# Two-layer graph attention kernel: splitting probabilities in place, y kept in SBUF, and h transposed by DMA instead of TensorE

**Trace summary.** The page is one execution under the profiler, slowest core; times in us unless marked ns, Lnnn a source line. Parts: engine busy times, 40 slices in busy tenths (PEclk is TensorE's granted clock), DMA queues, the critical chain, the costliest instruction groups (busy, mean ns, idle before and its releaser), DMA issues.

```text
span 1906.6 us, 23851 instructions
## 1 busy us (share of the span) xinstructions
PE 1826.3 (96%) x8710; PEld 869.6 (46%) x8710; DVE 987.5 (52%) x2067; ACT 660.2 (35%) x1062; POOL 70.4 (4%) x80
## 2 busy tenths in 40 slices
PE   6999969999999999999999999998879999999998
PEld 3444434444444444444444444444334444444444
DVE  7765445556655566666777778787872000000000
ACT  3322444444444454445444445453430000000000
POOL 0000000000000000000000000000000000000000
PEclk9999989999999999999999999999999999999999
DMA  5101366676677778888888989999999835454400
GB/s 187 46 22 50 94 157 170 171 186 178 176 190 204 177 177 199 211 208 212 219 213 230 224 226 244 249 241 268 283 218 223 215 87 129 105 132 105 110 17 22
DMA packets 542326, 322.78 MB, mean 169 GB/s; under 512 B 412176, under 2 KB 477200, under 8 KB 534032
## 3 DMA queue, kind: packets, MB, share of 16 engines
q1 hardware_dynamic: 542224, 321.46, 66.5%
HBM read 133.17 MB, written 87.56 MB: 116 GB/s over the span
## 4 chain that ended last, share of the span: by engine, by line
PE 70%; DMA 11%; DVE 7%; ACT 5%; issue 4%; SPq 3%; DVEq 0%; POOL 0%; ACTq 0%; POOLq 0%
PE banks L970 25%; PE banks L1095 23%; PE banks L1048 19%; DMA arena<-shared 9%; PE banks L976 3%; ACT probs L540 2%; DVE shared L656 2%; ACT shared L561 2%; SPq L326 1%; DMA scores_scratch<-scoresT_sb 1%; DVE probs L799 1%; DMA adj_scratch<-shared 1%; SPq L354 1%; DVE odd_half L788 1%; DVE probs L807 1%
## 5 line engine op out<-in xcount | busy, mean ns | idle before, releaser
L1048 PE MATMUL banks<-s_hi,arena 128*128 128x512 f16 x2048 | 634.1, 382 | 0.0
L1048 PE MATMUL banks<-s_lo,arena 128*128 128x512 f16 x1024 | 391.0, 382 | 0.0
L1048 PEld LDWEIGHTS banks<-s_hi,arena 128*128 128x128 f16 x2048 | 201.9, 99 | 235.9 <-issue 6.9
L561 ACT ACTIVATE shared<-probs 128x512 f16<-128x512 f32 x256 | 160.5, 627 | 368.9 <-DMA arena<-shared 358.7
L656 DVE SCALAR_TENSOR_TENSOR shared<-probs,shared 128x512 f16<-128x512 f32 x256 | 182.5, 715 | 200.2 <-ACT shared L561 198.8
L944 DVE TENSOR_TENSOR s_lo<-s_lo,probs 128x512 f32<-128x512 f32 x32 | 22.1, 692 | 403.6 <-ACT s_lo L625 391.0
L970 PE MATMUL banks<-gT_hi 128*128 128x512 f16 x576 | 219.3, 381 | 1.4 <-DVE s_lo L656 1.4
L970 PE MATMUL banks<-gT_lo,gT_hi 128*128 128x512 f16 x576 | 219.2, 381 | 0.0
L970 PE MATMUL banks<-gT_hi,gT_lo 128*128 128x512 f16 x576 | 219.1, 380 | 0.0
L1095 PE MATMUL banks<-gT_hi,arena 128*128 128x512 f16 x512 | 194.1, 379 | 0.0
L1095 PE MATMUL banks<-gT_hi,s_hi 128*128 128x512 f16 x512 | 194.1, 379 | 0.0
(11 more groups left out here) (88 smaller groups left out, 1600.6 us busy)
## 6 DMA issues: line engine op xcount, KB each, us to landing
arena<-in_adj SPq DMA_DIRECT2D x64, 1024.0 KB, 6.3
adj_scratch<-shared SPq DMA_DIRECT2D x128, 256.0 KB, 5.5
scores_scratch<-scoresT_sb SPq DMA_DIRECT2D x112, 256.0 KB, 2.3
probs<-scores_scratch SPq DMA_DIRECT2D x112, 256.0 KB, 3.6
arena<-in_x SPq DMA_DIRECT2D x8, 1024.0 KB, 5.5
x_sb<-in_x SPq DMA_DIRECT2D x32, 256.0 KB, 4.2
x_scratch<-x_sb SPq DMA_DIRECT2D x32, 256.0 KB, 5.7
probs<-x_scratch SPq DMA_DIRECT2D x8, 1024.0 KB, 6.1
```

The lines of the kernel that those rows point to most:

```text
L561: nc.scalar.activation(stage[:, n % STAGES, 0], probs[:, c * CW:(c + 1) * CW], ACT.Copy, scale=P_SCALE).then_inc(pT_hi_made, 1)
L1048: last = nc.tensor.matmul(att_ps[i % 2], pT[:, c, h, b, :], s[:, j, :], start=(j == 0 and m == 0), stop=(j == TILES - 1 and m == 2))
```

**Old kernel.**

| what | value |
|---|---|
| time, median of 3 runs | 1903.47 us (1900.23 to 1905.89) |
| profiled execution: time, span | 1908.44 us, 1906.6 us |
| TensorE matmul busy | 1826.3 us, 96% of the span |
| VectorE busy | 987.5 us, 52% |
| ScalarE busy | 660.2 us, 35% |
| DMA, mean share of 16 engines (hardware queue) | 66.5% |
| bytes moved | 322.78 MB in 542326 packets, 412176 of them under 512 B |
| chain of waits that ended last | PE 70%, DMA 11%, DVE 7%, ACT 5% |

**Reference program.**

```python
def layer0(x, adj, weight, bias, node_w, edge_w):
    node_att = softmax(x @ node_w, axis=0)
    h = x @ edge_w
    e = where(adj > 0, h @ h.T, -9e15)
    combined_att = node_att * softmax(e, axis=1)
    return adj * combined_att @ (x @ weight) + bias

def layer1(features, adj, weight):
    return relu((adj @ features) @ weight)

h = maximum(layernorm(x), 0);  x = x + layer0(h, adj, ...)
h = maximum(layernorm(x), 0);  x = x + layer1(h, adj, weight1)
```

**Modification.** In the second stage the product of probability and adj goes to a two-slot float32 buffer, and its halves are written in place of the chunk in the probability row (`halves` views `probs`). The DMA transposes read the halves there. The staging buffer and its wait on earlier transposes are gone; instead a chunk of the next row (masked out of PSUM or loaded from DRAM) waits for the transpose of that chunk of this row, and the loads stand two chunks later in the queue. h1 is split in natural layout, and one DMA transposes both halves into h1T; TensorE's four transposes and PSUM bank 6 are not used any more. y of tile i is formed one tile later and is evicted straight into columns of g whose scores are done, in a permuted order (`place`), so that the DRAM copy of y is gone. In the first stage h of groups 1 to 7 is split in natural layout too and transposed by four DMAs a group; group 0 keeps its transposes on TensorE. VectorE's order of small tasks in a tile is changed to fit. After the last tile the order is changed likewise.

```diff
+def product_at(i, c):
+    return i * CHUNKS + max(i - 2, 0) + c + (i >= 2 and c == CHUNKS - 1)
...
+def h1_at(i):
+    return product_at(i + 2, CHUNKS - 1) - 1
...
+def place(j):
+    return j % SUPER * CHUNKS + j // SUPER
...
         penalty = shared[:, 2048:4096].bitcast(bf16).rearrange("p (s n) -> p s n", s=2)
-        stage = shared[:, 4096:6144].rearrange("p (s h n) -> p s h n", s=STAGES, h=2)
+        product_sb = shared[:, 4096:6144].bitcast(f32).rearrange("p (s n) -> p s n", s=PRODUCTS)
+        halves = probs[:, :].bitcast(f16).rearrange("p (c h n) -> p c h n", c=CHUNKS, h=2)
...
+        h_hl = arena[:, 4].bitcast(f16).rearrange("p (t h d) -> p t h d", t=GT, h=2)
...
-            with sp.Fori(0, (GROUPS - 2) // 2) as s:
-                for half_ in range(2):
-                    g = s * 2 + half_
-                    sp.wait_ge(h_made, g * GT + GT)
-                    sp.dma_start(xg[:, half_], x_groups[bass.ds(g + 2, 1)].rearrange("o p t d -> (o p) t d")
-                                 ).then_inc(xg_in[half_], 16)
+            def transpose_h(g, slot, reused):
+                for t in range(GT):
+                    sp.wait_ge(h_lo_made, (g - 1) * GT + t + 1)
+                    if reused and t == 0:
+                        sp.wait_ge(s_done, (g - 1) * GT)
+                    sp.dma_start_transpose(hT[:, slot, :, :, t * P:(t + 1) * P].rearrange("p h k n -> p (h k) n"),
+                                           h_hl[:, t].rearrange("p h d -> p (h d)")).then_inc(hT_in[t], 16)
+            def load_xg(g, slot):
+                sp.wait_ge(h_made, (g - 1) * GT)
+                sp.dma_start(xg[:, slot], x_groups[g]).then_inc(xg_in[slot], 16)
+            load_xg(2, 0)
+            transpose_h(1, 1, False)
+            load_xg(3, 1)
+            for g in range(2, GROUPS - 2):
+                transpose_h(g, g % 2, True)
+                load_xg(g + 2, g % 2)
...
-                sp.wait_ge(pT_lo_made, (i - 1) * CHUNKS + c + 1)
+                sp.wait_ge(pT_in[c], i * 16)
...
                 sp.dma_start_transpose(pT[:, c].rearrange("p h b n -> p (h b) n"),
-                                       stage[:, n % STAGES].rearrange("p h n -> p (h n)")).then_inc(pT_in[c], 16)
+                                       halves[:, c].rearrange("p h n -> p (h n)")).then_inc(pT_in[c], 16)
+            def transpose_h1(i):
+                sp.wait_ge(h1_lo_made, i + 1)
+                wait_from(sp, y_done, i)
+                sp.dma_start_transpose(h1T[:, :, :, :].rearrange("p h k n -> p (h k) n"),
+                                       h1_hl[:, :, :].rearrange("p h d -> p (h d)")).then_inc(h1T_in, 16)
...
-            def store_y(i):
-                sp.wait_ge(y_lo_made, i + 1)
-                sp.dma_start(y_dram[i], y_out).then_inc(y_stored, 16)
...
-            def load_y_early(j):
-                for hl, to in ((0, y_hi), (1, y_lo)):
-                    sp.dma_start(to[:, j, :], y_dram[j, :, hl, :]).then_inc(y_in_early, 16)
...
                     store_x1(i - 2)
-                if i >= 3:
-                    store_y(i - 3)
-                if i == TILES - SUPER:
-                    sp.wait_ge(score_done, computed(TILES - SUPER, CHUNKS - 1))
-                    sp.wait_ge(y_stored, (TILES - CHUNKS) * 16)
...
                 for c in range(CHUNKS):
+                    if c == CHUNKS - 1 and i >= 2:
+                        transpose_h1(i - 2)
...
                         store_adj(i + 1, (c - 3) // 2)
-                    if i + 1 < TILES and c < (i + 1) // SUPER:
-                        load_scores(i + 1, c)
+                    if i + 1 < TILES and 2 <= c < 2 + (i + 1) // SUPER:
+                        load_scores(i + 1, c - 2)
...
-                    if i >= TILES - SUPER and c < CHUNKS - 1 and i < TILES - 1:
-                        load_y_early((i - (TILES - SUPER)) * CHUNKS + c)
+                if i + 1 < TILES:
+                    for c in range(CHUNKS - 2, (i + 1) // SUPER):
+                        load_scores(i + 1, c)
...
             load_adjT(0, 0, 0, adjT_in_first[0])
-            store_y(TILES - 3)
             load_adjT(0, 1, 0, adjT_in_first[1])
-            sp.wait_ge(score_done, computed(TILES - 1, CHUNKS - 1) + 1)
-            sp.wait_ge(y_stored, (TILES - 2) * 16)
-            for hl, to in ((0, y_hi), (1, y_lo)):
-                sp.dma_start(to[:, CHUNKS - 1:TILES - CHUNKS:CHUNKS, :],
-                             y_dram[CHUNKS - 1:TILES - CHUNKS:CHUNKS, :, hl, :].rearrange("j p d -> p j d")).then_inc(y_in_late, 16)
-                sp.dma_start(to[:, TILES - CHUNKS:TILES - 2, :],
-                             y_dram[TILES - CHUNKS:TILES - 2, :, hl, :].rearrange("j p d -> p j d")).then_inc(y_in_late, 16)
+            transpose_h1(TILES - 2)
...
+            def h_hi(g, t, slot):
+                act.wait_ge(h_made, g * GT + t + 1)
+                if not (isinstance(g, int) and g == 1):
+                    act.wait_ge(hT_in[t], (g - 1) * 16)
+                nc.scalar.activation(h_hl[:, t, 0], hg[:, slot, t], ACT.Relu).then_inc(h_hi_made, 1)
...
                     if ahead and not first:
-                        hT_hi(g + 1, m, 1 - slot)
+                        h_hi(g + 1, m, 1 - slot)
+                    if first and m >= 2:
+                        h_hi(1, 2 * m - 4, 1)
+                        h_hi(1, 2 * m - 3, 1)
...
                 act.wait_ge(probs_made, n + 1)
-                if n >= STAGES:
-                    act.wait_ge(pT_in[(n - STAGES) % CHUNKS], ((n - STAGES) // CHUNKS + 1) * 16)
-                nc.scalar.activation(stage[:, n % STAGES, 0], probs[:, c * CW:(c + 1) * CW], ACT.Copy,
+                nc.scalar.activation(halves[:, c, 0], product_sb[:, product_at(i, c) % PRODUCTS], ACT.Copy,
...
-            def h1T_hi_of(i):
-                act.wait_ge(h1T_done, i + 1)
-                nc.scalar.activation(h1T[:, 0].rearrange("p k n -> p (k n)"), h1T_ps, ACT.Relu).then_inc(h1T_hi_made, 1)
+            def h1_hi_of(i):
+                act.wait_ge(h1_made, i + 1)
+                wait_from(act, h1T_in, i * 16)
+                nc.scalar.activation(h1_hl[:, 0], product_sb[:, h1_at(i) % PRODUCTS], ACT.Relu).then_inc(h1_hi_made, 1)
...
                 act.wait_ge(y_done, i + 1)
-                nc.scalar.activation(y_out[:, 0] if i < TILES - 2 else y_hi[:, i], y_ps, ACT.Copy,
+                act.wait_ge(score_done, computed(i // SUPER * SUPER + SUPER - 1, CHUNKS - 1) + 1)
+                nc.scalar.activation(y_hi[:, place(i)], y_ps, ACT.Copy,
...
                 p_hi_of(i, 4)
-                if i >= 2:
-                    h1T_hi_of(i - 2)
+                if i >= 3:
+                    y_hi_of(i - 3)
...
                 p_hi_of(i, 6)
+                if i >= 2:
+                    h1_hi_of(i - 2)
...
+            def h_lo(g, t, slot):
+                dve.wait_ge(h_hi_made, (g - 1) * GT + t + 1)
+                nc.vector.scalar_tensor_tensor(out=h_hl[:, t, 1], in0=hg[:, slot, t], scalar=0.0, in1=h_hl[:, t, 0],
+                                               op0=ALU.max, op1=ALU.subtract).then_inc(h_lo_made, 1)
...
                     if ahead and not first:
-                        hT_lo(g + 1, m, 1 - slot)
+                        h_lo(g + 1, m, 1 - slot)
+                    if first and m >= 2:
+                        h_lo(1, 2 * m - 4, 1)
+                        h_lo(1, 2 * m - 3, 1)
...
                     dve.wait_ge(score_done, computed(i, c) + 1)
+                    wait_from(dve, pT_in[c], i * 16)
...
                 dve.wait_ge(exp_made, exp_count(i, c))
-                piece = probs[:, c * CW:(c + 1) * CW]
-                nc.vector.tensor_tensor(piece, piece, ring[n % RING][:, c % 4 * CW:(c % 4 + 1) * CW], ALU.mult).then_inc(probs_made, 1)
+                k = product_at(i, c)
+                if c == 0 and i >= 3:
+                    dve.wait_ge(h1_lo_made, i - 2)
+                elif c == CHUNKS - 1 and i >= 2:
+                    dve.wait_ge(pT_lo_made, i * CHUNKS + c)
+                else:
+                    wait_from(dve, pT_lo_made, i * CHUNKS + c - 1)
+                nc.vector.tensor_tensor(product_sb[:, k % PRODUCTS], probs[:, c * CW:(c + 1) * CW], ring[n % RING][:, c % 4 * CW:(c % 4 + 1) * CW], ALU.mult).then_inc(probs_made, 1)
...
                 dve.wait_ge(pT_hi_made, n + 1)
-                lo_of(stage[:, n % STAGES, 1], probs[:, c * CW:(c + 1) * CW], P_SCALE, stage[:, n % STAGES, 0], pT_lo_made)
+                lo_of(halves[:, c, 1], product_sb[:, product_at(i, c) % PRODUCTS], P_SCALE, halves[:, c, 0], pT_lo_made)
...
                 newton_step(STATS0 + i * TILE_STATS + 2, 1)
-                wait_from(dve, y_stored, min(i, TILES - 2) * 16)
-                nc.vector.tensor_scalar(h1_sb[:, :], x_sb[:, :], moments[:, 0, 0:1], rstd[:, 0:1],
+                dve.wait_ge(pT_lo_made, min((i + 2) * CHUNKS + CHUNKS - 2, TILES * CHUNKS))
```

(142 more changed lines are left out.)

7 lines of the change are left out of this document (removed).

**Estimate beforehand.** TensorE was taken to bound the first stage and the first two thirds of the tiles, idling only near the loop's end. Gains of 18 + 20 + 18 less 4 made 52 us, so 1903.5 becomes 1851 us, range 1832 to 1874.

**After the run.** The edit cost 7.0% of the run time.

The changed kernel takes 2036.34 us (median of four runs, 2031.91 to 2039.44) against 1904.01 us before. The ratio is 1.0696 with a 95% interval of 1.0668 to 1.0723: 7% slower, 132 us.

A forecast was written before the change was run, and what follows sets the result against it.

The forecast's parts named there:

- the 4 us charged for the later score loads: Late in the tile loop, score loads wait for a transpose to land, in a stretch with DMA share 0.99: 4 us lost.
- About 18 us: First stage: 112 of 128 transposes of h leave the full TensorE at 164 ns each, about 18 us won.
- About 20 us: Tile loop: 120 transposes of h1 leave TensorE at 164 ns each, about 20 us won.
- Two thirds of 28 us: Late in the tile loop: staging wait gone, y a tile later; two thirds of TensorE's roughly 28 us of waits, about 18 us.
- the first two terms: TensorE loses transposes of h in the first stage, about 18 us, and of h1 in the tile loop, about 20 us.
- the risk that late masks cost 4 us in each of the last 16 rows: Loads behind landing transposes delay masking in saturated DMA: 64 us over 16 tiles, about 1915 us; slower had chance 0.05.
- The last stage keeps its time: Last stage, after the tile loop: it does the same matmuls, so its time was to stay unchanged.

**Why the prediction was wrong.**

The forecast was 1851 us (1832 to 1874), 52 us faster; the kernel took 2036.3 us, 132 us more than before. The step that failed is the 4 us charged for the later score loads. The main cause of the 132 us is the place of these loads in the SyncE queue, together with VectorE's early masks. The change issues the load of a chunk two chunks later than before, while VectorE's in-order stream still masks that chunk of the next row ahead of a split of this row. With the loads moved one chunk forward and nothing else changed, the kernel took 1913.4 us instead of 2036.3 us; with the halves back in a staging buffer and each load right behind its transpose it took 1910.2 us, and 2054.6 us when the loads alone were moved two chunks back in that kernel. The reused buffer forces only the wait for the landed transpose, and that wait wasn't the cost: in the changed kernel the queue shows no wait for a landing ahead of a load.

The mechanism is a loop over three in-order streams. Before, the load of chunk c stood right behind the transpose of chunk c, and its mask stood ahead of the split of chunk c+3. In the changed kernel the load stands behind the transpose of chunk c+2, and the mask ahead of the split of chunk c+4. So the two chunks' work between load and mask must hold the issue, the landing (3.8 us at the median) and all that stands between in the queue. When it doesn't, the mask waits, the split behind it is late, the transpose of that split is late, and so is the load behind that transpose. The loop closes through TensorE too: a transpose needs its slot of pT, thus TensorE's products of the row before (the queue waited 36.4 us for these, against 1.7 before), and TensorE, in its own order, waits for ScalarE's copy of a score chunk that is masked after the row's loads (122.2 us of waiting in all, against 33.5 before). By this reading the row took 39 to 46 us however little TensorE had to do. Breaking the loop at VectorE, by masking nothing of the next row before all splits of this one, gave 1917.0 us with the queue untouched. A wait that VectorE's new order brought takes part: the load of x, between the transposes of chunks 4 and 5 in the queue, waits for h1, 136.0 us in all. Alone it doesn't bring the loss, as it stood at 111.0 us in the kernel with the staging buffer, which took 1910.2 us; and it fell to 3.3 us when the loads moved one chunk forward; what it adds was not separated. The Trainium skill, PSUM — Partial Sum Buffer, section Engine vs sequencer instructions, calls the queues of ScalarE, VectorE and GpSimd strict FIFO; the trace agrees, in that a split whose upper half ScalarE had finished at 1296.64 us starts only at 1302.84 us, after the mask that waited 4.17 us ahead of it.

Point by point:

- "About 18 us" from TensorE's transposes of h in the first stage, at 0.164 us each. The mechanism was right, the term was too large: row 0 comes 6.2 us sooner. A group of four row tiles in the steady stretch takes 21.18 us instead of 22.93, which is 0.109 us for each of 16 transposes, not the 0.164 us of busy time divided by count. What goes with an instruction is the distance between starts of the work around it, and here that was less than its share of busy time. The records below, of VectorE's variance in successive groups, are of the kernel before and then of the changed one. The start loses 2.5 us: the variance written at 62.59 us before comes at 65.11 us. TensorE waits 3.19 us there, in group 0, for VectorE's split of s, which now stands behind VectorE's splits of h for group 1, among other tasks.

```profile
108.44 0.17 DVE L684 TENSOR_SCALAR var_eps<-moments 128x4 f32<-128x4 f32 x1
131.37 0.17 DVE L684 TENSOR_SCALAR var_eps<-moments 128x4 f32<-128x4 f32 x1
```

```profile
107.46 0.17 DVE L706 TENSOR_SCALAR var_eps<-moments 128x4 f32<-128x4 f32 x1
128.64 0.17 DVE L706 TENSOR_SCALAR var_eps<-moments 128x4 f32<-128x4 f32 x1
```

- "About 20 us" from the transposes of h1, at the same price. Again right in kind: where TensorE is full, a row takes 44.1 us instead of 44.5 (0.11 us for each of four), about 13 us over 30 rows if it were full throughout. The changed kernel shows it only up to row 7, and then the loads hide it.

- "Two thirds of 28 us" from the late waits, because the staging wait goes. The staging wait did go, but no gain came of it. A kernel that left out the score loads needed 30 to 33 us a row late in the loop instead of 32 to 36, and 1849.7 us in all; that bounds what was there to win and doesn't price it, as the loads' traffic is gone too. That it lies next to the forecast of 1851 us is luck: the first two terms were too large, and before the change the loads were in the kernel. With the loads one chunk sooner the late rows took 33 to 38 us, and VectorE waited 66.3 us for loads in them, so even there the loads, and not staging, held the rows up.

- "I charge 4 us" for the loads. This is the step that failed. The prediction gave no working for the 4 us. It named the risk that late masks cost 4 us in each of the last 16 rows and bring 1915 us, but put it down to the landing of a transpose in a saturated stretch. It was neither: in the kernel without loads VectorE idled 2.3 us in all ahead of the masks that still waited for a landing, and in the changed kernel the DMA share of 1300 to 1470 us fell from 0.99 to 0.73. What had to be compared was the distance in program order from a load to its mask and from that mask back to the next load. The cost against the kernel before was 145 us over the 23 rows from 9 on, 6.3 us a row, and 7.4 us in each of the last 16; against the kernel without loads it was 187 us in all, in part because what the other terms won is hidden in the 145.

- "The last stage keeps its time": it did, about 494 us from the last row's maximum to the end both times (1906.6 less 1411.5, about 495, and 2036.3 less 1542.5, about 494).

What stays open: why the kernel with the staging buffer restored, which has the cheaper TensorE work, isn't faster than before (ratio 1.0029, 1.0012 to 1.0045). It gives its lead of 12 us back between rows 13 and 24, with ScalarE waiting 387.7 us for staging (358.7 before), one transpose more a row in the queue, and the queue waiting 111.0 us for h1 ahead of the load of x, which it didn't before; which of these does it was not separated. Nor was it tried, with the halves in place, to put the loads right behind their transpose.

**What to carry to other kernels.**

Where a buffer is reused in place, the next load must move behind the last reader; count how many of the consumer's in-order steps then lie between the issue of the load and its use, and whether the consumer's next step feeds that same queue. If it does, a step lost in distance can be paid in every turn of the loop, and moving the load forward or the consumer back by one step is worth trying first: here either gave back some 120 us. Price an instruction that leaves a full engine by the distance between starts around it, not by its busy time: here 0.109 us and not 0.164.

**What the runs showed of the hardware.**

A DMA transpose of two 128x512 halves held the SyncE queue for 1.24 us at the median, but for far longer right behind another one: the 21 that the changed kernel issued within 0.5 us of the transpose of h1, between 300 and 1430 us, held it for 3.5 to 5.7 us each. From 1000 to 1400 us a transpose of probabilities held it for 2.09 us on average in the changed kernel and for 1.54 us before. What stands behind is issued later by as much. This is not what cost the 132 us: in the kernel with no mask ahead of a split, which took 1917.0 us, the average was 2.19 us.

Where TensorE idled, its granted clock was lower: from 1300 to 1600 us, with TensorE busy 227.56 of 300 us, the mean was 0.87 of full speed, between the levels of 1.2 and 2.4 GHz, against 1.00 from 400 to 700 us in the kernel before, where it was busy throughout. A matmul of the scores took 390 to 392 ns on average over the changed kernel, against 380 to 381 before, and total matmul busy time rose to 1835.8 us from 1826.3 with 240 transposes fewer, so a part of the loss is in matmuls run slower.
